# Pair keys, one engine for all scatter one-hots, and transposes ahead of counting in a graph kernel's packing stage

**Trace summary.** How to read it: one execution, slowest core, us unless ns; L and a number is a source line. 1 busy time by engine, 2 the same in 40 slices (tenths; PEclk the granted TensorE clock), 3 DMA queues, 4 the chain that set the end, 5 groups by cost and what they waited for, 6 DMA issues and landing times. The chain is left out here.

```text
span 8640.6 us, 563982 instructions
## 1 busy us (share of the span) xinstructions
PE 7490.3 (87%) x228719; PEld 6386.0 (74%) x228719; DVE 6536.9 (76%) x13039; ACT 4071.0 (47%) x9117; POOL 5548.3 (64%) x5894
## 2 busy tenths in 40 slices
PE   4967758889999999999999999499999899949794
PEld 4856648889999999999999999344444454449794
DVE  5779979978888898888888888544444444478787
ACT  1229969944444444444444444244444444424242
POOL 2520000068888888888888888477777777738384
PEclk7559975589999999999999999799999999979797
DMA  5210026689999999999999999433333333249495
GB/s 80 92 47 0 0 69 246 247 299 342 338 338 339 340 340 336 340 340 338 340 340 338 339 338 339 122 77 79 78 79 79 79 79 77 64 161 339 161 338 166
DMA packets 833483, 1832.18 MB, mean 212 GB/s; under 512 B 245310, under 2 KB 306774, under 8 KB 831838
## 3 DMA queue, kind: packets, MB, share of 16 engines
q1 hardware_dynamic: 752974, 1777.08, 58.4%
q0 software_dynamic: 59776, 46.03, 4.8%
q10 hardware_dynamic: 20624, 7.81, 0.5%
HBM read 1667.67 MB, written 157.79 MB: 211 GB/s over the span
## 5 line engine op out<-in xcount | busy, mean ns | idle before, releaser
L1491 PE MATMUL banks<-arena 128*128 128x48 bf16 x58800 | 2352.6, 184 | 5.4 <-issue 5.4
L1491 PEld LDWEIGHTS banks<-arena 128*128 128x128 fp8e4 x58800 | 2270.5, 95 | 5.9 <-issue 5.7
L1457 DVE TENSOR_TENSOR banks<-banks,wslot 128x384 f32<-128x384 f32 (+1 forms) x3600 | 1984.5, 569 | 343.8 <-PE banks L1491 309.8
L1391 POOL TENSOR_TENSOR arena<-arena 128x768 bf16<-128x768 f32 (+2 forms) x1200 | 1838.3, 1540 | 422.6 <-DVE arena L1461 414.1
L1323 ACT CAST arena<-banks 128x384 bf16<-128x384 f32 (+1 forms) x2400 | 1178.8, 493 | 1872.6 <-DVE banks L1457 1693.7
L1491 PE MATMUL banks<-xc,arena 128*128 128x48 bf16 x24500 | 1943.0, 184 | 62.0 <-DVEq L1470 14.9
L1491 PEld LDWEIGHTS banks<-xc,arena 128*128 128x128 fp8e4 x24500 | 1864.4, 95 | 164.5 <-issue 104.7
L1773 POOL DMA_INDIRECT f<-node_table,idx x1568 | 1554.2, 991 | 557.6 <-issue 466.9
L1461 DVE TENSOR_TENSOR arena<-banks,arena 128x384 f32<-128x384 f32 (+1 forms) x2400 | 1350.4, 574 | 95.4 <-ACT arena L1323 2.3
L1505 PE MATMUL banks<-arena 32*128 32x144 bf16 x80400 | 1374.8, 222 | 21.5 <-issue 13.3
L1505 PEld LDWEIGHTS banks<-arena 32*128 32x128 bf16 x80400 | 1261.2, 93 | 49.2 <-issue 17.8
(11 more groups left out here) (385 smaller groups left out, 13650.6 us busy)
## 6 DMA issues: line engine op xcount, KB each, us to landing
arena<-onehots SPq DMA_DIRECT2D x1200, 512.0 KB, 4.9
arena<-onehots SPq DMA_DIRECT2D x1500, 256.0 KB, 5.2
arena<-onehots SPq DMA_DIRECT2D x300, 576.0 KB, 5.8
arena<-onehots SPq DMA_DIRECT2D x300, 544.0 KB, 5.3
arena<-in_dst SPq DMA_DIRECT2D x195, 512.0 KB
arena<-onehots SPq DMA_DIRECT2D x300, 288.0 KB
onehots<-arena SPq DMA_DIRECT2D x100, 768.0 KB, 3.2
arena<-key_rows SPq DMA_DIRECT2D x196, 196.0 KB
```

What stands on the lines that cost most here:

```text
L1391: nc.gpsimd.tensor_tensor(mp_low[b], mp_rest[b], mp_mid[b], ALU.subtract).then_inc(lo_done[b], 1)
L1457: nc.vector.tensor_tensor(bank, bank, w, ALU.mult).then_inc(m_done, 1)
L1491: m = nc.tensor.matmul(to, g_ring[b][:, i * P:(i + 1) * P], x_part, start=c == 0, stop=c == 2)
```

**Starting point.**

| | us |
|---|---|
| median of three runs (8632.92 to 8644.36) | 8639.95 |
| the profiled execution: its span, first to last instruction | 8640.6 |
| decoding, from its first instruction to TensorE's first packing matmul | 1182.25 to 1243.20 |
| packing, from there to the end of TensorE's last transpose | 1243.20 to 1739.64 |
| from there to the first instruction behind packing | 1739.64 to 1750.45 |
| one group of packing in the steady part | 19.71 |

**Computes.**

```python
def step(f, _):                         # layer 0, ten times
    msg = f[src] * edge_weight[:, None]
    agg = jax.ops.segment_sum(msg, dst, num_segments=n)
    f = (1.0 - ALPHA) * agg + ALPHA * feat_0
    return (f, None)
...
out_deg = jax.ops.segment_sum(ones, src, num_segments=n)      # layer 2
```

**Patch.**

- Decoding: the subtraction of 1 from `dst_key` moves up, ahead of the overflow column's steps, and signals `dst_decoded`. ScalarE fills `count_rep` (once its DMAs are issued) and, after `dst_decoded`, writes `dst_pair`, in which each destination key stands twice in bf16. VectorE's two instructions for `dst_b` and `count_rep` go.
- Packing, scatter one-hots: VectorE makes them for all six batches, and its operands are now written with an innermost dimension of two: `iota_b` as 64 pairs, and the key pair of a slot repeated 64 times. ScalarE's distance and Relu steps, GpSimd's key copies and their semaphores go.
- Packing, TensorE: in each batch the transposes come first and signal `turned_done`, the counting matmuls second and signal a new semaphore, `src_counted`. ScalarE still waits for `turned_done`; VectorE now waits for `src_counted` before it writes a `hot_src` buffer again.

```diff
+                    nc.scalar.copy(count_rep, iota_b[:, 0:P].unsqueeze(2).broadcast_to([P, P, max(NTILE)]))
+                    act.wait_ge(dst_decoded, 1)
+                    nc.scalar.copy(dst_pair, dst_key.unsqueeze(2).broadcast_to([P, SLOTW, 2]))
...
+                    nc.vector.tensor_scalar(dst_key, dst_key, -1.0, None, ALU.add).then_inc(dst_decoded, 1)
...
-                    link(nc.vector.tensor_scalar(dst_key, dst_key, -1.0, None, ALU.add))
                     link(nc.vector.tensor_copy(lo_b, lo_key))
-                    link(nc.vector.tensor_copy(dst_b, dst_key))
-                    link(nc.vector.tensor_copy(count_rep, iota_b[:, 0:P].unsqueeze(2).broadcast_to([P, P, max(NTILE)])))
...
-            def by_tile_outer(to, keys):
-                shape = [P, keys.shape[1], P]
-                return nc.vector.tensor_tensor(to.rearrange("p (t e) -> p t e", e=P), iota_b[:, 0:P].unsqueeze(1).broadcast_to(shape),
-                                               keys.unsqueeze(2).broadcast_to(shape), ALU.is_equal)
+            def by_tile_outer(to, pairs):
+                shape = [P, pairs.shape[1], P // 2, 2]
+                return nc.vector.tensor_tensor(to.rearrange("p (t e two) -> p t e two", e=P // 2, two=2),
+                                               iota_b[:, 0:P].rearrange("p (e two) -> p e two", two=2).unsqueeze(1).broadcast_to(shape),
+                                               pairs.unsqueeze(2).broadcast_to(shape), ALU.is_equal)
...
-                            dve.wait_ge(turned_done, d * NBATCH + (b + 1))
+                            dve.wait_ge(src_counted, d * NBATCH + (b + 1))
...
-                            if b != ACT_B:
-                                dve.wait_ge(sent[b], d * 16 + 16)
-                                by_tile_outer(s_part(b), dst_b[:, at]).then_inc(s_hot, 1)
+                            dve.wait_ge(sent[b], d * 16 + 16)
+                            by_tile_outer(s_part(b), dst_pair[:, at, :]).then_inc(s_hot, 1)
...
-                            for i in range(b * 3, min(b * 3 + 3, NTILE[ACT_B])):
-                                m = nc.scalar.activation(far[:, i * P:(i + 1) * P], iota_b[:, 0:P], ACT.Abs, bias=key_now[:, i:i + 1], scale=-1.0)
-                            m.then_inc(s_far, 1)
-                        act.wait_ge(s_far, d * NBATCH + NBATCH)
-                        act.sem_inc(sent_seen, 1)
-                        nc.scalar.activation(s_part(ACT_B), far, ACT.Relu, bias=1.0, scale=-1.0).then_inc(s_hot_a, 1)
```

More of the change, by code:

```diff
@@ L1010, in place_slots @@
             lo_key, dst_key = part(0, SLOTW), part(SLOTW, SLOTW)
-            lo_b, dst_b = (part(at, SLOTW // 2 + 1, BF16)[:, 0:SLOTW] for at in (20000, 21300))
-            count_rep = part(22600, P * max(NTILE) // 2, BF16).rearrange("p (e t) -> p e t", t=max(NTILE))
-            moved, m_zero, d_step = local("slots_moved"), local("slots_zeroed"), local("decode_step")
+            lo_b = part(20000, SLOTW // 2 + 1, BF16)[:, 0:SLOTW]
+            dst_pair = part(21300, SLOTW, BF16).rearrange("p (s two) -> p s two", two=2)
+            count_rep = part(23800, P * max(NTILE) // 2, BF16).rearrange("p (e t) -> p e t", t=max(NTILE))
+            moved, m_zero, d_step, dst_decoded = local("slots_moved"), local("slots_zeroed"), local("decode_step"), local("dst_decoded")
             with nc.Block() as block:
@@ L1069, in _ @@
                     link(nc.vector.tensor_scalar(lo_key, lo_key, -1.0, None, ALU.add))
-                    link(nc.vector.tensor_scalar(dst_key, dst_key, -1.0, None, ALU.add))
                     link(nc.vector.tensor_copy(lo_b, lo_key))
-                    link(nc.vector.tensor_copy(dst_b, dst_key))
-                    link(nc.vector.tensor_copy(count_rep, iota_b[:, 0:P].unsqueeze(2).broadcast_to([P, P, max(NTILE)])))
-            clear([moved, m_zero, d_step])
+            clear([moved, m_zero, d_step, dst_decoded])
             packed = part(4950, ROW_COLS)
@@ L1082, in place_slots @@
             hi_hot = part(28900 + 2 * P, NB // 2 + 1, BF16)[:, 0:NB]
-            deg_zero = local("degrees_zeroed")
+            deg_zero, src_counted = local("degrees_zeroed"), local("pack_counted")
             sent_seen, both_seen = (local(f"pack_{n}") for n in ("sent_seen", "both_seen"))
[L1085 to L1089, removed]
             def src_tiles(b):
@@ L1115, in _ @@
                             by_tile_inner(src_tiles(b), lo_b[:, at]).then_inc(src_hot, 1)
-                            if b != ACT_B:
-                                dve.wait_ge(sent[b], d * 16 + 16)
-                                by_tile_outer(s_part(b), dst_b[:, at]).then_inc(s_hot, 1)
-                    dve.wait_ge(turned_done, NGRP * NBATCH + 2)
+                            dve.wait_ge(sent[b], d * 16 + 16)
+                            by_tile_outer(s_part(b), dst_pair[:, at, :]).then_inc(s_hot, 1)
+                    dve.wait_ge(src_counted, NGRP * NBATCH + 2)
                     nc.vector.tensor_copy(outdeg[:, :], degrees)
@@ L1124, in _ @@
                     pe.sem_inc(turned_done, 2)
+                    pe.sem_inc(src_counted, 2)
                     pe.sem_inc(g_kept, 2)
@@ L1131, in _ @@
                             for i in range(NSRC[b]):
[L1132 to L1137, removed]
                                 m = nc.tensor.transpose(turned[b % 2][:, i * P:(i + 1) * P], src_tiles(b)[:, :, i], ident_b[:, :])
                             m.then_inc(turned_done, 1)
+                            for i in range(NSRC[b]):
+                                s = FIRST_TILE[b] + i
+                                m = nc.tensor.matmul(degrees[:, s:s + 1], src_tiles(b)[:, :, i], ones_b[:, 0:1], start=False, stop=True,
+                                                     skip_group_check=True)
+                            if NTILE[b] > NSRC[b]:
+                                m = nc.tensor.matmul(degrees, src_tiles(b)[:, :, NSRC[b]], hi_hot, start=False, stop=True, skip_group_check=True)
+                            m.then_inc(src_counted, 1)
                 @block.scalar
                 def _(act):
-                    act.sem_inc(s_hot_a, 1)
                     with act.Fori(0, NGRP) as d:
@@ L1153, in _ @@
                             m.then_inc(g_kept, 1)
-                            if b == 0:
-                                act.wait_ge(key_ready, d + 1)
-                                act.sem_inc(sent_seen, 1)
-                            for i in range(b * 3, min(b * 3 + 3, NTILE[ACT_B])):
-                                m = nc.scalar.activation(far[:, i * P:(i + 1) * P], iota_b[:, 0:P], ACT.Abs, bias=key_now[:, i:i + 1], scale=-1.0)
-                            m.then_inc(s_far, 1)
-                        act.wait_ge(s_far, d * NBATCH + NBATCH)
-                        act.sem_inc(sent_seen, 1)
-                        nc.scalar.activation(s_part(ACT_B), far, ACT.Relu, bias=1.0, scale=-1.0).then_inc(s_hot_a, 1)
[L1164 to L1169, removed]
                 @block.sync
@@ L1178, in _ @@
                             sp.sem_inc(both_seen, 1)
[L1179 to L1182, removed]
+                            sp.wait_ge(s_hot, d * NBATCH + (b + 1))
                             sp.sem_inc(both_seen, 1)
@@ L1187, in _ @@
                         sp.wait_ge(sent[b], 16 * NGRP + 16)
-            clear([key_asked, key_ready, s_far, s_hot_a, deg_zero, sent_seen, both_seen, src_hot, turned_done, g_kept, s_hot, *sent])
+            clear([deg_zero, src_counted, sent_seen, both_seen, src_hot, turned_done, g_kept, s_hot, *sent])
             held.close()
```

**Predicted.** ScalarE was taken to bound packing before, TensorE after, at 16.6 us a group. Packing -82.2, decoding -2.8 and the end -2.7 sum to -87.7 us, from 8640.6 to 8552.9, stated as 8553, range 8510 to 8575.

**Effect.** Run time went down by 1.0%.

| | before | changed |
|---|---|---|
| median, us | 8640.52 (8632.92 to 8644.36) | 8554.08 (8550.25 to 8555.01) |
| profiled span, us | 8640.6 | 8553.2 |
| one packing group, us | 19.71 | 16.74 |

The ratio is 0.9896, 95% interval 0.9883 to 0.9909: 86.4 us, 1.0% faster. The forecast was 8553.

A forecast was written before the change was run, and what follows sets the result against it.

The forecast's parts named there:

- The bound of before: Packing: ScalarE sets the old 19.71 us group, with VectorE under one us behind.
- The scatter instruction: Packing, VectorE: the pair form runs at the fast rate, 1.22 us for 2048 elements, 1.35 for 18 columns, 1.29 for 17.
- the 8673 of the first: Packing, VectorE: the pair form does not pack, a group takes 21.3 us, total 8673 us; chance 0.07.
- the price of a stride: Packing, VectorE: the pair form packs but strided reading makes each scatter instruction 1.97 us, total 8626 us; chance 0.05.
- the second rival: Packing, VectorE: it packs but each pair costs more, a group of 19.4 us, total 8626 us; chance 0.05.
- TensorE as the new bound: Packing: TensorE's group costs 16.6 us (bounds 16.5 and 16.9), more than VectorE's 14.7 or ScalarE's 12.
- The sum's largest term: Packing: TensorE's time from first weight load to last transpose falls from 496.4 to 414.2 us, -82.2.
- The order "costs nothing": Packing, TensorE: putting transposes before counts costs nothing while TensorE is the bound, at 16.6 us a group.
- 0.97 us at a full loop: Packing: what the new order, with transposes 0.97 us earlier in the batch, would give back if ScalarE were the bound.
- Decoding: Before packing: VectorE loses two instructions, -2.8 us, with ScalarE's 4.3 us copy for the pairs hidden.
- The end: From TensorE's last transpose in packing to the next stage: 10.81 us become 8.1, -2.7 us.
- The clock: Packing, TensorE: granted clock stays at 0.50; the rival, a rise to 1.00, gives 8513 us, chance 0.06.

The follow-up runs named there:

- e5: Kernel before with pair keys alone for VectorE's five scatter instructions, ScalarE still making the sixth batch: 8640.9 us, ratio 0.9995.
- e6: Kernel before with TensorE's new order (transposes first, counts second) and its separate signal alone: 8646.3 us, ratio 1.0002.
- e9: Kernel before with its counting matmuls 64 columns wide and nothing else: 8676.5 us, ratio 1.0040.
- e2: Changed kernel with single keys broadcast along an innermost dimension of 128 instead of pairs, all six batches: 8662.5 us, ratio 1.0026 to the kernel before.
- e3: Changed kernel without the counting matmuls, source degrees left at zero: 8496.3 us, ratio 0.9834 to the kernel before.
- e4: Changed kernel with each counting matmul 64 columns wide, one column of ones and 63 of zeros: 8499.0 us, ratio 0.9839 to the kernel before.
- e7: Changed kernel with an 8-column ScalarE copy at the head of the group's loop, so the table loads early: 8551.3 us, ratio 0.9894 to the kernel before.
- e1: Changed kernel with TensorE's old order, counts before transposes and one signal behind both: 8584.1 us, ratio 0.9936 to the kernel before.
- e8: Changed kernel with 64-column counts, early table load and source keys stored 100 to a group: 8494.2 us, ratio 0.9827 to the kernel before.

**Why the prediction was right, and where it was not.**

**The bound of before.** ScalarE, full at 98% in its own stage. e5 (VectorE relieved), e6 (TensorE's order turned round) and e9 (TensorE's clock raised) bring nothing. That VectorE stood close behind is its 96%; e2 gives VectorE the sixth batch in the old form and loses, with VectorE full at 21.2 us.

**The scatter instruction.** 1.22 us for 2048 elements, 1.35 for 2304, 1.28 for 2176, against 1.22, 1.35 and 1.29. The pair form runs at the fast rate with rows of two. The two rivals on VectorE fall: e2, without the form, comes near the 8673 of the first (8662.5, with 21.2 us a group against 21.3), and the price of a stride, 1.97 us, is not there. The measured 1220 ns agrees with the rule for two results a cycle in the Trainium skill (Vector Engine (DVE) Microarchitecture Reference, Performance modes). The Trainium skill's rule that a port keeps its full rate only in runs of two adjacent words (same page, Measured stream behaviour) was named beside the second rival; the trace shows no such price for a pair that is read again.

**TensorE as the new bound.** Right: 99% busy, and e3 and e4 free the time at once. The group came to 16.74 us for 16.6; without its wait it is the 16.51 of e7, the 16.5 that the prediction had as its lower bound. The sum's largest term is therefore -78.7 us (417.7 from the first weight load at 1241.00 to 1658.70, against 496.4) where -82.2 stood, and the 3.5 us are 25 x 0.14. I had counted ScalarE's two copies a batch, 12 us a group, and left out its table load and the third copy; it is busy 13.1 us a group (78% of 16.74), and e7 shows that the load makes the wait.

**The order "costs nothing" and gives nothing.** This step failed. The prediction kept TensorE's 16.6 us with either order; e1 shows 17.86 with the old one. The forecast was not harmed, since the new order is in the change, but the reason given for it was wrong: ScalarE does not need 2 us for every batch, but 3.5 for batch 0. The price "0.97 us at a full loop" was written down for a ScalarE bound, and there e6 shows nothing of it; what decides is that one batch's lateness, and e1's 1.1 us a group is its size.

**Decoding.** The chain from VectorE's first instruction to its first source one-hots shrank by 2.86 us (24.03 from 26.89), as worked out (2.8), but it began 0.7 us later, behind the DMAs, so the stage gave 2.2.

**The end.** 7.8 us for 8.1: -3.0 for -2.7.

**The sum.** -78.7 - 2.2 - 3.0 = -83.9 for -87.7. The span shows -87.4. The other 3.5 us lie in the 6887 us behind packing (6890.2 before), where no instruction was changed; over all eleven profiled executions that part spreads over 9 us (6885.4 to 6894.8), so they tell nothing of the change. So the 1 us between forecast and result is luck to that extent: terms off by 3.8 us, offset by 3.5.

**The clock.** Right that it stays at 0.50 with the same mix. e4 shows that the mix matters. The prediction also leaned on the ranking row, 93% busy at 0.50. The same stretch reads 1.00 in e1 and e5, with the same busy time (last section), so that argument is weaker than it looked; the packing rows, where the transposes confirm the reading (sixteen in 1.70 us against 1.08 in e4), carry it.

**What to carry to other kernels.**

When two engines are nearly level, work out each half of a change alone; here either half alone gives nothing or costs, and together, with the new order, they give 1%. A key that is broadcast along the innermost dimension can be stored twice and broadcast one dimension further out, which halved VectorE's compare. And where TensorE stays at its low clock though it is busy all the time, look for very narrow matmuls: padding them with zero columns was free here and released the clock. It pays only where TensorE is the bound: on the kernel before (e9) it gained nothing and cost 37 us, most of it in ScalarE's waits for GpSimd.

**What the runs showed of the hardware.**

- **In packing wider counting matmuls raised the granted clock while the engine's busy share fell.** 99% busy with every second matmul one column wide: granted clock 0.50. 91% busy with those 64 wide: 1.00. 68% busy with transposes alone: 0.70. The Trainium skill (TensorE: Matmul & The Clock Gate, Part 1: The HAM clock gate) says that the gate goes by how busy TensorE has been recently. The busy shares of the profile do not order these three clocks, so they do not agree with it as they stand.
- **A 64-column matmul costs no more than a one-column one here.** At clock 0.50 sixteen take 1.08 us of weight loads (e9, 1506.69 us), sixteen one-column ones 1.07 to 1.14. At clock 1.00 the 64-column ones take 1.08; one-column ones were not seen there.
- **An odd first element costs VectorE's packed mode time per row.** 2048 elements in rows of 16 take 1.35 us from an odd element and 1.22 from an even one, 0.13 us over 128 rows; e8 takes that away. The Trainium skill (Vector Engine (DVE) Microarchitecture Reference, Performance modes) says that 4-byte alignment makes no difference to the mode. At 1.35 us, far below the 2.28 of the slow form, the mode does stay, but the time changes.
- **ScalarE's table is loaded anew in every turn of the packing loop**, 1.28 us, though in the changed kernel all its work there is one kind of copy: the load stands at the first ACTIVATE of the loop. A tiny copy ahead of the loop's first wait moves it into idle time (e7).
- **A GpSimd copy of 17 elements took 0.2 to 0.9 us in most groups of the kernel before, but 5.5 to 10.8 us in some of its variants**: 12 of 23 copies in e9 (1250 to 1740 us, the others 0.28 to 2.23), one in the kernel before (6.24), one in e6 (10.78). In the long ones VectorE ran without a gap until just before the copy's end.
- **A granted clock can be recorded wrongly.** In e1 and e5 the ranking stage (200 to 600 us) shows 1.00 and in the kernel before it shows 0.50, and the same matmul group there (L539) takes 391, 391 and 392 ns. So one of the readings is wrong, and a clock column is to be read together with the time of a matmul.
